# Spreading attention weights in 64x64 tiles from half of the rows, with another order of the last nine units

### Which function is being tuned?

```python
cand = candidate_features @ Wi + bi                 # 512 x 64
hist = history_features @ Wi + bi                   # 512 x 200 x 64
hidden = relu((cand @ Wq)[:, None, :] + hist @ Wk)  # 512 x 200 x 64
scores = where(arange(200) < length, hidden @ Wv, -1e9)
attn = softmax(scores, axis=1)
interest = einsum('bs,bse->be', attn, hist)
avg = sum(hist * mask, axis=1) / length
x = concatenate([interest, cand, avg], axis=1)      # 512 x 192
x = relu(bn(x @ W1 + b1)); x = relu(bn(x @ W2 + b2)); x = relu(bn(x @ W3 + b3))
out = sigmoid(x @ Wo + bo)
```

### What was edited?

The score rows get another place. Rows 0 to 63 of a superblock now hold the first quad of each unit, rows 64 to 127 the second. The one-hot weights of the spread are therefore needed on 64 rows only, and `spread_attn(unit)` issues eight matmuls of 64 by 64: for each pair of a quad (v), each quad (at, its half of the rows) and each half of the output partitions (h). A quad writes the bank that is its own (`attn_ps[:, at]`). A unit is spread in one step and waits for one semaphore count. The one-hot table has one set for all superblock positions of a half, and POOL makes it from an iota and a comparison instead of a memset and six selects.

The keys of one pair (both of its users) now share a bank, so the j-th column tile of `keys` takes the half h into bank h^j. The queries are computed in that layout by four matmuls of 128 columns in place of two of 256.

In ACT's loop the exponential stands behind all four relus of its unit. In DVE's loop the reciprocal of the lengths stands in unit 3 and the mean of perceptron part 0 in unit 58; both stood behind the loop. Part 0 now holds 224 pairs, part 1 the last 32. From unit 55 on the spreads alternate between `attn_ps` and `hist_ps`, two banks each.

```diff
+FREE_AT = UNITS - DELAY
+PART_UNITS = UNITS - 8
+MLP_PARTS = (slice(0, UNIT_PAIRS * PART_UNITS), slice(UNIT_PAIRS * PART_UNITS, HALF))
...
-        def attn_bank(q):
-            if q >= FREE_AT:
-                return (attn_ps[:, 0, :], attn_ps[:, 1, :], hist_ps[:, 0, :], hist_ps[:, 1, :])[q % 4]
-            return attn_ps[:, q % 2, :]
+        def attn_banks(unit):
+            return hist_ps if unit >= FREE_AT and unit % 2 == 1 else attn_ps
...
-            pool.memset(spread[:, :, :, :], 0.0).then_inc(spread_made, 1)
-            for copy in range(COPIES):
-                for h in range(2):
...
-                    pool.affine_select(out=v, in_=v, compare_op=ALU.not_equal, fill=1.0,
...
+            pool.wait_ge(row_item_made, 1)
+            pool.tensor_scalar(spread[:, :, :], row_item[:, :, :], param("row"), 1.0,
+                               ALU.is_equal, ALU.mult).then_inc(spread_made, 1)
...
                 j, at = divmod(unit + 1 - MAX_AT, SB_UNITS)
-                relu(unit, (0,))
+                relu(unit)
                 if at == 0 and j >= 0:
                     exponent(j)
-                relu(unit, (1,))
             exponent(LAST)
...
-                for u in range(2):
+                for j in range(2):
                     for h in range(2):
-                        product = pe.matmul(key_ps[64 * u:64 * u + 64, h, 0:QCOLS], key_weights(h),
-                                            kept[64 * h:64 * h + 64, first:first + 2, u, :], start=True, stop=True)
+                        product = pe.matmul(key_ps[64 * j:64 * j + 64, h ^ j, 0:QCOLS], key_weights(h),
+                                            kept[64 * h:64 * h + 64, first:first + 2, h ^ j, :], start=True, stop=True)
                 product.then_inc(key_ready, 1)
...
-                        quad = (SB_QUADS * j + 2 * c + k % 2) % HID_SLOTS
-                        product = pe.matmul(score_ps[32 * c:32 * c + 32, j % 2, 0:SEQ], wv_rows[:, k, :],
-                                            hidden[:, quad, k // 2, :], start=(k == 0), stop=(k == 3))
+                        quad = (SB_QUADS * j + 2 * k + c // 2) % HID_SLOTS
+                        product = pe.matmul(score_ps[32 * c:32 * c + 32, j % 2, 0:SEQ], wv_rows[:, c % 2, k, :],
+                                            hidden[:, quad, c % 2, :], start=(k == 0), stop=(k == 3))
...
-            def spread_attn(q):
-                j, quad = divmod(q, SB_QUADS)
-                if quad == 0:
+            def spread_attn(unit):
+                j, k = divmod(unit, SB_UNITS)
+                if k == 0:
                     pe.wait_ge(parts_ready, j + 1)
-                if FREE_AT + 2 <= q < FREE_AT + 4:
+                if unit == FREE_AT:
                     pe.wait_ge(masked_summed, HALF)
                 else:
-                    wait(pe, attn_summed, 2 * (q - (4 if q >= FREE_AT + 4 else 2)) + 2)
-                bank = attn_bank(q)
-                for u in range(2):
-                    for h in range(2):
-                        product = pe.matmul(bank[64 * h:64 * h + 64, u * SEQ:(u + 1) * SEQ], spread[:, 2 * quad + u, h, :],
-                                            parts[:, j % 2, :], start=True, stop=True)
+                    wait(pe, attn_summed, UNIT_PAIRS * (unit - 1 if unit > FREE_AT else unit))
+                banks = attn_banks(unit)
+                for v in range(2):
+                    for at in range(2):
+                        rows = slice(64 * at, 64 * at + 64)
+                        for h in range(2):
+                            product = pe.matmul(banks[64 * h:64 * h + 64, at, v * SEQ:(v + 1) * SEQ],
+                                                spread[rows, TILE_ROWS * v + 2 * k + h, :], parts[rows, j % 2, :],
+                                                start=True, stop=True)
                 product.then_inc(attn_spread, 1)
...
-            def attended_sum(q, users=(0, 1)):
-                dve.wait_ge(attn_spread, q + 1)
-                wait(dve, attn_summed, 2 * (q - 1))
-                bank = attn_bank(q)
-                for u in users:
-                    col = 2 * q + u
-                    dve.tensor_tensor_reduce(scratch[:, q % 2, u, :], bank[:, u * SEQ:(u + 1) * SEQ],
-                                             kept[:, q % KEPT_SLOTS, u, :], 1.0, 0.0, ALU.mult, ALU.add,
-                                             attended[:, col:col + 1]).then_inc(attn_summed, 1)
+            def attended_sum(unit, pairs=range(UNIT_PAIRS)):
+                dve.wait_ge(attn_spread, unit + 1)
+                banks = attn_banks(unit)
+                for c in pairs:
+                    at, v = divmod(c, 2)
+                    q = 2 * unit + at
+                    col = UNIT_PAIRS * unit + c
+                    wait(dve, attn_summed, col - 3)
+                    dve.tensor_tensor_reduce(scratch[:, at, v, :], banks[:, at, v * SEQ:(v + 1) * SEQ], kept[:, q % KEPT_SLOTS, v, :],
+                                             1.0, 0.0, ALU.mult, ALU.add, attended[:, col:col + 1]).then_inc(attn_summed, 1)
...
                 if at == 0 and j >= 0:
                     maximum(j)
                 if unit >= DELAY:
-                    attended_sum(2 * (unit - DELAY))
-                    attended_sum(2 * (unit - DELAY) + 1)
-            q = 2 * (UNITS - DELAY)
-            dve.wait_ge(early_landed, 16)
-            dve.wait_ge(count_ready, 1)
-            dve.wait_ge(masked_summed, HALF)
-            attended_sum(q)
-            attended_sum(q + 1)
-            attended_sum(q + 2)
-            dve.reciprocal(inv_len[:, :], pair_len).then_inc(inv_len_ready, 1)
-            attended_sum(q + 3)
+                    attended_sum(unit - DELAY)
+                if unit == 3:
+                    dve.reciprocal(inv_len[:, :], pair_len).then_inc(inv_len_ready, 1)
+                if unit == PART_UNITS + 2:
+                    dve.wait_ge(early_landed, 16)
+                    dve.wait_ge(count_ready, 1)
+                    dve.wait_ge(inv_len_ready, 1)
+                    mean(0)
+            first = UNITS - DELAY
+            attended_sum(first)
+            attended_sum(first + 1)
+            store_interest(0)
+            mean(1)
+            attended_sum(first + 2)
             maximum(LAST)
-            attended_sum(q + 4)
-            attended_sum(q + 5)
+            attended_sum(first + 3)
             invert(LAST)
-            attended_sum(q + 6)
...
             dve.wait_ge(split_steps, done + 3)
             dve.tensor_scalar(part_b[:, :], rest[:, :], param("keep2"), None, ALU.mult).then_inc(split_steps, 1)
-            dve.wait_ge(inv_len_ready, 1)
-            mean(0)
+            attended_sum(first + 4, (2,))
             dve.wait_ge(split_steps, done + 4)
-            dve.wait_ge(attn_spread, SB_QUADS * (LAST - 1))
+            dve.wait_ge(attn_spread, SB_UNITS * (LAST - 1))
             dve.tensor_tensor(parts[:, bank, :], rest[:, :], part_b[:, :], ALU.subtract).then_inc(parts_ready, 1)
-            for q in range(q + 8, FREE_AT):
-                attended_sum(q)
-            store_interest(0)
-            mean(1)
-            for q in range(FREE_AT, QUADS):
-                attended_sum(q)
+            attended_sum(first + 4, (3,))
+            for unit in range(first + 5, UNITS):
+                attended_sum(unit)
             store_interest(1)
```

More of the change, by code:

```diff
@@ L24 @@
 SB_UNITS = SB_QUADS // 2
-SB_PAIRS = 2 * SB_QUADS
+UNIT_PAIRS = 4
 SUPERBLOCKS = QUADS // SB_QUADS
@@ L87, in build @@
         item = sb("item", [128, SEQ])
-        spread = sb("spread", [128, SB_PAIRS, 2, EMB], BF16)
+        spread = sb("spread", [128, 2 * TILE_ROWS, EMB], BF16)
         hidden = sb("hidden", [128, HID_SLOTS, 2, SEQ])
@@ L291, in _, with relu @@
         def _(act):
-            def relu(unit, quads=(0, 1)):
+            def relu(unit):
                 act.wait_ge(key_ready, unit + 1)
                 wait(act, scored, unit // SB_UNITS - 1)
-                for at in quads:
+                for at in range(2):
                     g = 2 * unit + at
-                    for h in range(2):
-                        act.activation(hidden[:, g % HID_SLOTS, h, :], key_ps[:, h, at * SEQ:(at + 1) * SEQ], ACT.Relu,
-                                       bias=query[:, 2 * g + h:2 * g + h + 1]).then_inc(relu_done, 1)
+                    for v in range(2):
+                        act.activation(hidden[:, g % HID_SLOTS, v, :], key_ps[:, v, at * SEQ:(at + 1) * SEQ], ACT.Relu,
+                                       bias=query[:, 2 * g + v:2 * g + v + 1]).then_inc(relu_done, 1)
             def exponent(j):
@@ L366, in queries @@
                 pe.wait_ge(folded_ready, 1)
-                for u in range(2):
-                    product = pe.matmul(attn_ps[64 * u:64 * u + 64, 0, 0:HALF], folded[:, :],
-                                        candT[:, u, :, :].rearrange("f g h -> f (g h)"), start=True, stop=True)
```

(6 more changed lines are left out.)

89 lines of the change are left out of this document (40 added, 49 removed).

### What did one profiled run look like?

How to read it: one execution, slowest core, us unless ns; L and a number is a source line. 1 busy time by engine, 2 the same in 40 slices (tenths; PEclk the granted TensorE clock), 3 DMA queues, 4 the chain that set the end, 5 groups by cost and what they waited for, 6 DMA issues and landing times.

```text
span 231.3 us, 6395 instructions
## 1 busy us (share of the span) xinstructions
PE 214.4 (93%) x2106; PEld 87.3 (38%) x2106; DVE 178.0 (77%) x1087; ACT 103.8 (45%) x302; POOL 65.8 (28%) x115
## 2 busy tenths in 40 slices
PE   5999989999999999999999999999999999975873
PEld 2423324343434343343434343434343344422431
DVE  0455556979797998979797979797988979799750
ACT  2035363545445354455353545454453554354123
POOL 6963060413223140505050403223140505040000
PEclk9999999999999999999999999999999999999587
DMA  6999997887868786868787987878687930000000
GB/s 175 376 423 417 420 348 267 281 284 252 292 220 287 248 294 249 291 221 300 233 290 255 292 278 243 301 238 298 224 291 257 294 137 3 0 4 0 3 0 2
DMA packets 10226, 53.72 MB, mean 232 GB/s; under 512 B 1105, under 2 KB 2001, under 8 KB 10194
## 3 DMA queue, kind: packets, MB, share of 16 engines
q1 hardware_dynamic: 10194, 53.32, 66.4%
HBM read 53.32 MB, written 0.00 MB: 230 GB/s over the span
## 4 chain that ended last, share of the span: by engine, by line
PE 77%; ACT 10%; issue 6%; DVE 4%; DMA 2%; SPq 0%; ACTq 0%; DVEq 0%
PE hist_ps L386 30%; PE key_ps L398 24%; PE score_ps L409 10%; PE attn_ps L425 9%; ACT hidden L299 6%; DMA history<-history_dram 2%; ACT weights L307 2%; DVE scratch L532 2%; PE key_ps L437 1%; DVE inv_len L592 1%; PE score_ps L448 1%; PE key_ps L443 1%; PE score_ps L456 1%; ACT x L315 0%; PE attn_ps L368 0%
## 5 line engine op out<-in xcount | busy, mean ns | idle before, releaser
L299 ACT ACTIVATE hidden<-key_ps,query 128x200 f32<-128x200 f32 x256 | 90.2, 428 | 101.0 <-PE key_ps L398 101.0
L521 DVE SCALAR_TENSOR_TENSOR kept<-item,lens,hist_ps 128x200 f32<-128x200 f32 x256 | 93.9, 419 | 14.1 <-PE hist_ps L386 14.1
L386 PE MATMUL hist_ps<-history,params 128*64 128x400 f32 x512 | 99.5, 510 | 1.4 <-DMA history<-history_dram 1.4
L532 DVE CUSTOM_DVE_ANT_0 scratch<-attn_ps,kept 128x200 f32<-128x200 f32 x248 | 76.1, 362 | 25.4 <-PE attn_ps L425 23.5
L398 PE MATMUL key_ps<-kept,params 64*64 64x400 f32 x512 | 57.9, 520 | 4.3 <-ACT hidden L299 3.7
L386 PEld LDWEIGHTS hist_ps<-history,params 128*64 128x64 f32 x512 | 32.8, 139 | 33.0 <-issue 30.1
L253 POOL TENSOR_SCALAR attn<-weights,inv_sum 128x200 f32<-128x200 f32 x15 | 6.5, 435 | 128.9 <-DVE inv_sum L548 128.9
L425 PE MATMUL attn_ps<-parts,spread 128*64 128x200 bf16 x496 | 34.9, 258 | 2.8 <-DVE attended L532 2.8
L425 PEld LDWEIGHTS attn_ps<-parts,spread 128*64 128x64 bf16 x496 | 19.7, 109 | 36.7 <-issue 30.7
L398 PEld LDWEIGHTS key_ps<-kept,params 64*64 64x64 f32 x512 | 14.1, 131 | 44.7 <-issue 37.6
L409 PE MATMUL score_ps<-hidden,wv_rows 128*32 128x200 f32 x512 | 25.0, 336 | 1.0 <-ACT hidden L299 1.0
(11 more groups left out here) (67 smaller groups left out, 56.7 us busy)
## 6 DMA issues: line engine op xcount, KB each, us to landing
history<-history_dram SPq DMA_DIRECT2D x63, 800.0 KB, 4.7
history<-history_dram SPq DMA_DIRECT2D x2, 400.0 KB, 4.8
candT<-candidates_dram SPq DMA_DIRECT2D x1, 256.0 KB, 5.1
params<-parameters_dram SPq DMA_DIRECT2D x1, 248.5 KB, 12.3
params<-parameters_dram SPq DMA_DIRECT2D x1, 226.0 KB, 2.5
lens_raw<-lengths_dram SPq DMA_DIRECT2D x1, 136.0 KB, 4.4
probability<-result SPq DMA_DIRECT2D x1, 2.0 KB
```

The source lines that it names most:

```text
L299: act.activation(hidden[:, g % HID_SLOTS, h, :], key_ps[:, h, at * SEQ:(at + 1) * SEQ], ACT.Relu, bias=query[:, 2 * g + h:2 * g + h + 1]). ...
L386: product = pe.matmul(hist_ps[64 * h:64 * h + 64, g % 2, 0:QCOLS], param("wi"), history[:, slot, h, 2 * at:2 * at + 2, :].rearrange("f p s ...
L521: dve.scalar_tensor_tensor(out=kept[:, g % KEPT_SLOTS, u, :], in0=item[:, :], scalar=pair_len[:, col:col + 1], in1=hist_ps[:, g % 2, u * S ...
L532: dve.tensor_tensor_reduce(scratch[:, q % 2, u, :], bank[:, u * SEQ:(u + 1) * SEQ], kept[:, q % KEPT_SLOTS, u, :], 1.0, 0.0, ALU.mult, ALU ...
```

### What were the times without the change?

| | us |
|---|---|
| three runs | 233.96, 234.30, 234.71 (median 234.3) |
| the profiled execution | 233.41 |
| its span on the core | 231.3 |
| PE busy | 214.4 (93%) |
| DVE busy | 178.0 (77%) |
| ACT busy | 103.8 (45%) |
| POOL busy | 65.8 (28%) |

### Did it help?

Change in run time: -5.0%.

| us | before | after |
|---|---|---|
| median of 4 runs each, beside each other | 234.19 (233.96 to 234.71) | 222.29 (221.14 to 223.05) |
| the profiled execution | 233.41 | 222.31 |
| its span | 231.3 | 220.2 |
| PE busy | 214.4 (93%) | 206.5 (94%) |
| DVE busy | 178.0 (77%) | 174.7 (79%) |

The ratio is 0.9495, with an interval of 0.946 to 0.953: 11.9 us faster. The forecast was 221.0, with 218.0 to 223.5 as its own range and 218.0 to 226.2 with the rivals in it.

A forecast was written before the change was run, and what follows sets the result against it. PE was taken to bound the loop, with a wait for ACT once in four units. Savings 9.3 + 0.3 + 4.9 = 14.5 from 233.41 gave 218.9, median-adjusted 219.8, plus 1.2 for waits: 221.0 us; range 218 to 223.5, with rivals 218.0 to 226.2.

The forecast's parts named there:

- The spread: Loop: eight matmuls in two steps of four cost 0.18 us; plain units fall from 2.64 to 2.51, 3.4 over 26.
- second rival: Spread in the loop: tiles don't run side by side, spread costs 0.66, plain units 2.99, total 245.5 us; chance 0.03.
- third rival: Loop: a drain of about 0.11 us also between keys and spread, 4.5 lost, total 225.5; chance 0.11.
- ACT's order: Loop: exponential behind the four relus removes the wait for ACT; unit falls from 2.93 to 2.51 us, 15 x 0.42 = 6.3.
- The score unit: Loop unit with a score: one more shape change, 4.11 us against 4.13, counted as nothing.
- allowance of 0.03: Loop: waits between the nearly level PE, ACT and DVE, 0.03 us in each of 41 units, 1.2 added.
- first rival: Loop: DVE becomes the pace, plain units stay at 2.64, 9.6 us saved, total 224.7; chance 0.15.
- The mean: Part 0's mean on DVE in unit 58, 0.82 us long: PE waits between 0 and 0.8, taken as 0.4.
- The handing over: Last keys, at the loop's end: keys come ahead of the spreads, floor of 2.49 replaces 2.82, 0.3 us saved.
- Behind the last keys: From last keys to end: maximum later, but mean and part 0's stages leave the chain; 20.1 against 25.0, 4.9 us saved.
- PE now has that product early: 0.5: End: ACT's part-0 result waited 0.52 for PE, holding back part 1's third activation; the earlier product saves 0.5 us.
- fourth rival: Behind the loop: later maximum and part 0's stages keep the chain at 25.0, total 225.9 us; chance 0.11.

### Why was the prediction right?

**The spread.** It adds two steps of four, as forecast: a unit without waits is 2.50, which is 0.17 more than keys and projection alone; 0.18 was taken. The second rival, serial tiles, would have made it 2.99; it is refuted. PE's timeline from inside the group shows the second step, and the view of weight loads that of the spread:

```profile
99.79 0.34 PE L430 MATMUL attn_ps<-parts,spread 64*64 64x200 bf16 x6
```

```profile
99.44 0.13 PEld L430 LDWEIGHTS attn_ps<-parts,spread 64*64 64x64 bf16 x4 [0.18 <-issue]
```

The spread's weights are loaded from 99.44, while the keys' matmuls run, and its first matmul starts at 99.78, 0.73 behind the keys. With the shape undone it is 0.84 (102.44 to 103.28). So the change of shape ahead of the spread cost 0.11, and float32 to bfloat16 in one shape costs no such 0.11: the third rival is refuted. Whether the 0.11 is a drain or the loading of the weights these runs don't tell: with the shape undone they are loaded only from 103.27 on, with the first matmul. The 0.11 is not saved, it moved: the eight matmuls take less, but the projection behind them now changes the shape. This agrees with the rule of the Trainium skill in "TensorEngine Tiling (Array Packing)", "Key Properties", that a change of mode drains and a change of tile doesn't.

**ACT's order.** 2.93 became 2.50, forecast 2.51. The run with this part alone shows it apart.

**The score unit** was forecast at 4.11 and took 4.11.

**DVE: a term mis-sized.** I put both plain units at 2.51 and took an allowance of 0.03 in each of 41 units, 1.2. The waits are real, but not spread: the second plain unit takes 0.08 more, in 12 superblocks. (One more unit, 54 to 55, takes 2.65, and 2.72 with lighter sums; why stays open.) It is the inversion's 0.08, which my 2.51 of DVE's work had left out. Lighter sums took it away. So the first rival's mechanism is there, in one unit of four; the score unit lets DVE catch up, as was said against it, and the rival's 2.64 doesn't come. DVE ends these 12 units now, at about 1.0 us in all. The Trainium skill says in "TensorEngine Tiling (Array Packing)", "PSUM Bottleneck", that faster tiles can hand the bound to the engine that empties PSUM; here that happened in those units alone.

**The mean: a term mis-sized.** It cost 0.78, of which I had counted 0.4; the bounds were 0 and 0.8, so it came out at the upper one. DVE had no slack where it stands. Placed in DVE's gap it costs nothing.

With these, the loop gained 8.7: 9.3 were forecast before the allowance and 8.1 with it. The handing over gained 0.32, forecast 0.3.

**The start** had no term of its own, and needed none: POOL was done in time (its table took 3.72, I had estimated 5.2, and its last work for superblocks 0 and 1 ended at 10.55, with the first score at 26.00). The 1.2 lost there goes with the clock, as shown above.

**Behind the last keys** the steps came out as forecast up to the last interest: 2.71, 5.21, 8.81 and 15.08, forecast 2.7, 5.4, 8.95 and 15.0. The last of these is luck. The run with 15 warm-ups has the same code there and its parts at the same 8.81. Its window from the parts to the interest:

```profile
204.73:210.27 5.54, 4.62 (x46) 1.54 (x46) 5.31 (x38) 1.44 (x2) 0.00 (x0) 1.00 0.00 0
```

At full clock it takes 5.54, and the interest comes 14.35 behind the last keys. In the changed kernel the same stretch (207.26 to 213.53) takes 6.27, at a granted clock of 0.72. So the 5.5 that the prediction added up was right, the 0.5 that it put on top for the last spread didn't come, and 0.73 of half clock took its place.

The step that failed is the last: "PE now has that product early: 0.5". From interest to end it takes 6.66, forecast 5.1, before 5.67. The run with ACT's order undone has the same code there, and its full clock until 219.69. Its product, its interest, and a window:

```profile
217.59 0.91 PE L463 MATMUL score_ps<-x,params 32*1 32x448 f32 x2
```

```profile
218.52 0.24 DVE L563 TENSOR_SCALAR interest<-attended,params 128x32 f32<-128x32 f32 x1
```

```profile
215.70:219.60 3.90, 3.12 (x24) 1.21 (x24) 3.02 (x21) 0.98 (x2) 0.00 (x0) 1.00 0.00 0
```

There the product takes 0.91 and is out of the way in time, and the end is 5.53 behind the interest. ACT's second and third activations of part 1 split this stretch: before (the third, 228.69, is in the earlier trace rows), in the changed kernel, and with ACT's order undone:

```profile
227.24 0.37 ACT L319 ACTIVATE x<-score_ps,bn_shift,bn_scale 64x32 f32<-64x32 f32 x1 [0.39 <-PE score_ps L448]
```

```profile
216.44 0.40 ACT L320 ACTIVATE x<-score_ps,bn_shift,bn_scale 64x64 f32<-64x64 f32 x1 [0.57 <-PE score_ps L454]
...
217.35 0.40 ACT L324 ACTIVATE x<-score_ps,bn_shift,bn_scale 32x64 f32<-32x64 f32 x1
```

```profile
220.30 0.40 ACT L320 ACTIVATE x<-score_ps,bn_shift,bn_scale 64x64 f32<-64x64 f32 x1 [0.56 <-PE score_ps L455]
...
221.21 0.40 ACT L324 ACTIVATE x<-score_ps,bn_shift,bn_scale 32x64 f32<-32x64 f32 x1
```

| us | before | changed | ACT's order undone |
|---|---|---|---|
| interest to second activation | 1.56 | 2.91 | 1.78 |
| second to third activation | 1.45 | 0.91 | 0.91 |
| third activation to the end | 2.66 | 2.84 | 2.84 |

The gain of 0.5 did come, at the third activation. What the prediction left out is the rest: the product, now ahead of stage 1, holds it back at half clock, and stage 1 is slower itself, 1.13 together (2.91 less 1.78). Another 0.4 (0.22 and 0.18) is lost in both runs. Of it 0.14 is again the clock, which both have at half for the last products: the run with lighter sums, at full clock until 212.40, takes 1.64 in the first row. What is left goes with part 1's 32 pairs in place of 16, but no run changes these alone. Of the 1.6 missed at the end, then, 1.1 is the half clock at the product and 0.4 the two losses.

The fourth rival, no gain behind the loop, is refuted by the ends: 19.4 to 21.8 us behind the last keys in every profiled run with the new order, 25.0 and 27.2 in the two with the old one (before, and with ACT's order alone, there at half clock from 207.00 on). No run undoes the new order by itself, so how much of the gain is the mean's, the stages' or the spreads' is argued, not shown. Why the clock falls where it does stays open: three runs of the changed kernel had it fall 11.0 to 11.6 us behind the last keys, the run with 15 warm-ups 15.2 behind.

The forecast of −13.3, then, less 0.6 (the loop, better than with its allowance), plus 1.6 (the end) and 1.2 (the start), is the −11.1 of the spans.

### What carries over to other kernels?

Read a unit's floor for each engine before paying for a faster one: here PE's 2.64 could only fall by 0.13, because DVE's work stood at 2.51 and the loop through ACT at 2.49. Extra work for an engine without slack costs nearly its full length (0.78 of 0.84), and nothing in the gap where that engine waits anyway. Edits of less than 1 us in such a kernel are judged by the intervals in the trace; the time of a run moves by more with the clock at the start and the end.

### What did the runs show that was not expected?

- Eight matmuls on four independent tiles began as two fours, also when the code had each tile's two matmuls near each other (99.62 and 99.71).
- The same program got its full clock at 8.70 in one run and at 15.48 in another, and its second keys 3.25 us earlier for it.
- Two matmul records of 32x448 took 0.91 at a granted clock of 1.00 and 1.65 at 0.50.
- With the same code behind the loop and the parts at the same 8.81, the end came 19.88 us behind the last keys in one run and 21.74 in another: the clock fell 15.2 us behind them in the first and 11.6 in the second.
